# Graph attention and experts: three pairs and two single windows a step in place of four pairs

**Trace summary.** The page is one execution under the profiler, slowest core; times in us unless marked ns, Lnnn a source line. Parts: engine busy times, 40 slices in busy tenths (PEclk is TensorE's granted clock), DMA queues, the critical chain, the costliest instruction groups (busy, mean ns, idle before and its releaser), DMA issues. The chain is left out here.

```text
span 4918.5 us, 71899 instructions
## 1 busy us (share of the span) xinstructions
PE 3227.2 (66%) x12879; PEld 2382.4 (48%) x12880; DVE 2845.3 (58%) x7388; ACT 1673.4 (34%) x3669; POOL 3437.1 (70%) x3727
## 2 busy tenths in 40 slices
PE   6566666666666666664666666666666666649993
PEld 5444444444444444443444444444444444427672
DVE  6656556556555655655565665566566566544444
ACT  4333333333333333322333343343333333312222
POOL 5777777777777777766777777777777777737323
PEclk8778777878777878776777777777777877769996
DMA  5555555555555555564555555555555555554225
GB/s 158 140 137 139 142 139 139 140 139 138 140 140 138 140 140 138 140 112 126 142 145 147 144 144 147 145 144 145 145 144 144 146 144 144 138 161 144 88 80 177
DMA packets 327512, 686.29 MB, mean 140 GB/s; under 512 B 78480, under 2 KB 154392, under 8 KB 327165
## 3 DMA queue, kind: packets, MB, share of 16 engines
q0 software_dynamic: 175456, 482.08, 37.4%
q1 hardware_dynamic: 151401, 203.05, 14.5%
q10 hardware_dynamic: 596, 0.53, 0.0%
HBM read 618.23 MB, written 75.11 MB: 141 GB/s over the span
## 5 line engine op out<-in xcount | busy, mean ns | idle before, releaser
L1084 POOL DMA_INDIRECT rows<-table,idx x3296 | 3116.6, 946 | 1014.7 <-issue 973.4
L1233 PE MATMUL bank<-rows,hit 128*128 128x260 f32 (+1 forms) x6656 | 2336.4, 514 | 1442.4 <-DVE acc L1343 1439.0
L1233 PEld LDWEIGHTS bank<-rows,hit 128*128 128x128 f32 x6656 | 1632.3, 258 | 1930.2 <-DVE acc L1343 1441.9
L1330 DVE TENSOR_TENSOR rows<-rows,bank 128x1024 f32<-128x1024 f32 x832 | 975.0, 1213 | 54.2 <-ACT rows L1119 54.2
L1316 DVE TENSOR_TENSOR arg<-rows,bank 128x32 f32<-128x32 f32 (+1 forms) x416 | 73.8, 177 | 1600.4 <-DMA rows<-table,idx 1600.1
L1116 ACT ACTIVATE arg<-arg 128x32 f32<-128x32 f32 (+1 forms) x416 | 91.0, 219 | 2507.9 <-DVE arg L1323 2507.9
L1343 DVE TENSOR_TENSOR acc<-acc,bank 128x260 f32 (+1 forms) x1664 | 698.7, 420 | 31.4 <-PE bank L1233 5.2
L1294 DVE TENSOR_TENSOR hit<-bank,dst_loc 128x256 f32<-128x256 f32 x1664 | 695.8, 419 | 0.0
L1110 ACT ACTIVATE hit_t<-gap,ones 128x1024 bf16<-128x1024 bf16 x416 | 477.6, 1148 | 44.6
L1103 ACT ACTIVATE gap<-loc,minus_node 128x1024 bf16<-128x1024 bf16 x416 | 476.4, 1145 | 12.2 <-DMA loc<-loc_row 12.0
L1220 PE MATMUL bank<-du,hit_t 128*128 x3328 | 313.2, 176 | 69.9 <-ACT hit_t L1110 62.6
(11 more groups left out here) (256 smaller groups left out, 2151.4 us busy)
## 6 DMA issues: line engine op xcount, KB each, us to landing
loc<-loc_row SPq DMA_DIRECT2D x416, 256.0 KB
rows<-table,idx POOLq DMA_INDIRECT x3296
sent<-zeros SPq DMA_DIRECT2D x208, 66.3 KB
xe<-sent SPq DMA_DIRECT2D x106, 128.5 KB
got<-back SPq DMA_DIRECT2D x96, 128.0 KB, 3.5
fw<-in_L_ffn_W SPq DMA_DIRECT2D x16, 512.0 KB, 9.0
table<-acc POOLq DMA_DIRECT2D x49, 130.0 KB
table<-acc SPq DMA_DIRECT2D x49, 128.5 KB
```

Of the source, the lines that this page charges most:

```text
L1084: pool.indirect_dma_start(rows[:, way, n, 0:R], None, table, bass.IndirectOffsetOnAxis(idx[:, way, n:n + 1], 0)).then_inc(rows_in[way], 16)
L1233: last = nc.tensor.matmul(sum_bank[m][:, 0:R], hit[:, way, n, :], rows[:, way, n, 0:R], start=(n == m * PAIR), stop=(n == (m + 1) * PAIR - 1))
L1330: nc.vector.tensor_tensor(r, r, weight[:, some, :].unsqueeze(3).to_broadcast([P, PIECE, H, D // H]), ALU.mult).then_inc(scaled, 1)
```

**Starting point.**

| | before |
|---|---|
| time, median of 3 runs | 4921.01 us (4920.12 to 4923.51) |
| the profiled execution: its own time, its span | 4920.26 us, 4918.5 us |
| busy: TensorE, VectorE, ScalarE, GpSimd | 3227.2, 2845.3, 1673.4, 3437.1 us |
| steps a layer, items a step | 208, 8 |
| gathers in the edge phases (L1084), busy time of one | 3296, 946 ns |
| first and last gather of the edge phases (L1084) begin at | 134.2 us, 4312.5 us |
| mean granted TensorE clock | 0.793 of 2.4 GHz |

**Reference program.**

```python
def reference(x, src, dst, ...):            # x 6250 x 256; 200,000 edges, sorted by dst
    x = x + gat(gat(layernorm(x)))          # two graph attention layers, 4 heads and 1, elu between
    x = x + moe(layernorm(x))               # 8 experts, the best two of each row

def gat_layer(x, W, a_src, a_dst, b):       # the edges and a loop on every node
    h = (x @ W).reshape(n, heads, -1)
    e = leaky_relu(al_s[src] + al_d[dst], 0.2)     # al_s, al_d: h times a_src, a_dst
    ex = exp(e - segment_max(e, dst)[dst])
    return segment_sum(h[src] * ex / segment_sum(ex, dst)[dst], dst) + b

def moe(x):
    probs = softmax(x @ gate_w + gate_b)
    return sum of the two largest probs times (gelu(x @ W1[e] + b1[e]) @ W2[e] + b2[e])
```

**Patch.** A step holds three pairs (items 0 to 5) and two single items (6 and 7), each single one with a tile of its own: five sums a step instead of four. The tiles' items are no longer rounded up to even numbers, and a layer has 202 steps. The five sums rotate over the same four PSUM banks. Planning works out, for each tile, how many of its items go to pairs, with one more small product. The shift phases gather three steps. The tiles' riding work lags by three turns, not four. The gate's bias is a third matmul of the gate's product instead of an addition in the routing. The two expert results of a row lie in adjacent rows of `back`, and one DMA a tile loads both.

```diff
-PAIRS = (WINDOWS + NT - 1 + NT) // 2
-STEPS = -(-2 * PAIRS // (SETS * ST)) * SETS
+STEPS = -(-(WINDOWS + NT - 1) // (2 * ST)) * 2
+PAIRED = 6
+UNITS = ((0, 1), (2, 3), (4, 5), (6,), (7,))
+HALVES = ((0, 1), (2, 3, 4))
-AHEAD = 2
+AHEAD = 3
 # start_phase, rank_tiles on VectorE; the rest of the plan moves to pair_items, a tile later
+                    done.then_wait(ts(allowed[:, :], items_to[:, 1:2], PAIRED / 2.0 / ST, 0.5 / ST - 0.5, ALU.mult, ALU.add))
+                    done.then_wait(nc.vector.tensor_single_scalar(allowed[:, :], allowed[:, :], ROUND, ALU.add))
+                    done.then_wait(nc.vector.scalar_tensor_tensor(excess[:, :], allowed[:, :], -ROUND, most[:, 1:2],
+                                                                  ALU.add, ALU.subtract))
+                    ts(excess_diag[:, :], kp.ident[0:NT, 0:NT], excess[:, :], None, ALU.mult).then_inc(excess_ready, 1)
+                def pair_items():
+                    dve.wait_ge(excess_spread, 1)
+                    done.then_wait(tt(under[:, :], less[:, 0, :], kp.bank[4][0:NT, 128:128 + NT], ALU.mult))
+                    done.then_wait(nc.vector.tensor_reduce(least[:, 0:1], under[:, :], AX.X, ALU.min))
+                    done.then_wait(tt(least[:, 1:2], least[:, 0:1], excess[:, :], ALU.min))
+                    done.then_wait(tt(paired[:, :], most[:, :], least[:, :], ALU.add))
+                    done.then_wait(nc.vector.tensor_single_scalar(paired[:, :], paired[:, :], 2.0, ALU.mult))
+                    done.then_wait(tt(single_to[:, :], items_to[:, :], paired[:, :], ALU.subtract))
...
 # edge_phase
-    HALF = ST // PAIR // 2
-    LAG = 4
+    SUMS = len(UNITS)
+    LAG = 3
 # TensorE
-                    for m in range(half * HALF, (half + 1) * HALF):
-                        if not number(s) or s >= 1:
-                            pe.wait_ge(added, (s - 1) * 2 * HALF + m + 1)
-                        for n in range(m * PAIR, (m + 1) * PAIR):
-                            last = nc.tensor.matmul(sum_bank[m][:, 0:R], hit[:, way, n, :], rows[:, way, n, 0:R],
-                                                    start=(n == m * PAIR), stop=(n == (m + 1) * PAIR - 1))
+                    for m in HALVES[half]:
+                        if not number(s) or s * SUMS + m >= 4:
+                            pe.wait_ge(added, s * SUMS + m - 3)
+                        for n in UNITS[m]:
+                            last = nc.tensor.matmul(sum_bank[(way + m) % 4][:, 0:R], hit[:, way, n, :], rows[:, way, n, 0:R],
+                                                    start=(n == UNITS[m][0]), stop=(n == UNITS[m][-1]))
...
+                    if not first_layer:
+                        last = nc.tensor.matmul(side[:, 0:EXPERTS], kp.ones[0:1, :], gate_bias[:, :], start=False, stop=True)
 # VectorE, in a step
                     if far:
                         make_hit(s + 2, later, 3)
+                    if follows:
+                        add_sum(s - 1, way - 1, 4, tiles)
                     if ahead:
                         for piece in range(PIECES):
                             scale_rows(s + 1, nxt, piece)
 # expert_phase
-                dve.wait_ge(gb_in, 16)
-                done.then_wait(tt(fb.logits[:, :, :], fb.logits[:, :, :], over_t(gb[:, :]), ALU.add))
 # combine_phase
-                    for a in range(2):
-                        sp.dma_start(got[0:few(t), j, a, :], kp.back[bass.ds((t + a * NT + SLOT_TILES) * P, few(t)), :]).then_inc(got_in[j], 16)
+                    sp.dma_start(got[0:few(t), j, :, :],
+                                 kp.back[bass.ds((2 * t + SLOT_TILES) * P, 2 * few(t)), :].rearrange(
+                                     "(p a) d -> p a d", a=2)).then_inc(got_in[j], 16)
```

More of the change, by code:

```diff
@@ L51 @@
 BIG = 1.0e30
-ROUND = float(1 << 23)
+ROUND = float(3 << 22)
 SLOT_TILES = (2 * N + EXPERTS * (P - 1)) // P
@@ L176, in build @@
             fb.loads = fb.sem("ffn_weights_in")
[L177 removed]
+            expert_phase(nc, keep, fb, fw1, fw2, fb1, fb2)
             combine_phase(nc, keep, fb, out)
@@ L224, in start_phase @@
         low = b.sb("low", [P, NT + 1], F32)
-        item = b.sb("item", [P, BLOCKS], F32)
+        single = b.sb("single_item", [P, 1], F32)
+        single_2 = b.sb("single_item_of_two", [P, ST - PAIRED], F32)
         below = b.sb("below", [rows, NT + 1, SPLIT], F32)
@@ L230, in start_phase @@
         length = b.sb("length", [NT, NT + 1], F32)
-        even = b.sb("even_length", [NT, NT + 1], F32)
+        half = b.sb("half_length", [NT, NT + 1], F32)
         key = b.sb("key", [NT, NT + 1], F32)
[L233 to L236, removed]
+        less = b.sb("less", [NT, 3, NT], F32)
+        rank = b.sb("rank", [NT, 1], F32)
+        items_to = b.sb("items_to", [NT, 2], F32)
+        most = b.sb("most_pairs_to", [NT, 2], F32)
+        allowed = b.sb("allowed_pairs", [NT, 1], F32)
+        excess = b.sb("excess", [NT, 1], F32)
+        excess_diag = b.sb("excess_diag", [NT, NT], F32)
+        under = b.sb("excess_under", [NT, NT], F32)
+        least = b.sb("least_excess", [NT, 2], F32)
+        paired = b.sb("paired_to", [NT, 2], F32)
+        single_to = b.sb("single_to", [NT, 2], F32)
+        place_of = b.sb("low_and_offsets", [NT + 1, 3], F32)
         tile_id = b.sb("tile_id", [NT, 1], F32)
         by_rank = b.sb("tile_by_rank", [NT, NT], F32)
-        item_row = b.sb("item_row", [NT, BLOCKS * P], F32)
         past = b.sb("item_past", [NT, BLOCKS * P], F32)
-        within = b.sb("item_within", [NT, BLOCKS * P], F32)
+        within = b.sb("item_within", [NT + 1, BLOCKS * P], F32)
         tile_f = b.sb("tile_f", [P, BLOCKS], F32)
@@ L282, in start_phase @@
         items_placed = b.sem("items_placed")
+        place_set = b.sem("place_columns_set")
+        excess_ready = b.sem("excess_ready")
+        excess_spread = b.sem("excess_spread")
         within_ready = b.sem("within_ready")
@@ L310, in start_phase @@
         place = lambda t: XSETS if t == NT - 1 else t % XSETS
+        by_step = lambda a, r: a[0:r, :].rearrange("t (s n) -> t s n", n=ST)
         with nc.Block() as block:
@@ L324, in _ @@
                                allow_small_or_imprecise_dtypes=True).then_inc(const_done, 1)
-                nc.gpsimd.iota(item[:, :], [[P, BLOCKS]], base=0, channel_multiplier=1,
-                               allow_small_or_imprecise_dtypes=True).then_inc(const_done, 1)
+                nc.gpsimd.iota(by_step(within, NT + 1)[:, :, 0:PAIRED], [[PAIRED, BLOCKS * P // ST], [1, PAIRED]], base=0,
+                               channel_multiplier=0, allow_small_or_imprecise_dtypes=True).then_inc(const_done, 1)
+                nc.gpsimd.iota(by_step(within, NT + 1)[:, :, PAIRED:ST], [[ST - PAIRED, BLOCKS * P // ST], [1, ST - PAIRED]],
+                               base=0, channel_multiplier=0, allow_small_or_imprecise_dtypes=True).then_inc(const_done, 1)
                 nc.gpsimd.iota(low_key[:, 0:NT], [[P, NT]], base=0, channel_multiplier=0,
@@ L495, in rank_tiles @@
                                                                   ALU.mult, ALU.add))
-                    done.then_wait(ts(even[:, :], length[:, :], 0.5, 0.25, ALU.mult, ALU.add))
-                    done.then_wait(nc.vector.tensor_single_scalar(even[:, :], even[:, :], ROUND, ALU.add))
-                    done.then_wait(ts(even[:, :], even[:, :], -ROUND, 2.0, ALU.add, ALU.mult))
+                    done.then_wait(ts(half[:, :], length[:, :], 0.5, -0.25, ALU.mult, ALU.add))
+                    done.then_wait(nc.vector.tensor_single_scalar(half[:, :], half[:, :], ROUND, ALU.add))
@@ L499, in rank_tiles @@
+                    done.then_wait(nc.vector.tensor_single_scalar(half[:, :], half[:, :], -ROUND, ALU.add))
                     done.then_wait(ts(less[:, 0, :], key[:, 0:NT], key[:, NT:NT + 1], None, ALU.is_lt))
-                    done.then_wait(tt(less[:, 1, :], less[:, 0, :], even[:, 0:NT], ALU.mult))
-                    done.then_wait(nc.vector.tensor_reduce(rank[:, :], less[:, :, :], AX.X, ALU.add))
-                    done.then_wait(tt(end[:, :], rank[:, 1:2], even[:, NT:NT + 1], ALU.add))
@@ L503, in rank_tiles @@
-                    tt(place_of[:, 1:2], start[:, NT:NT + 1], rank[:, 1:2], ALU.subtract).then_inc(within_ready, 1)
+                    tt(less[:, 1, :], less[:, 0, :], length[:, 0:NT], ALU.mult)
+                    done.then_wait(tt(less[:, 2, :], less[:, 0, :], half[:, 0:NT], ALU.mult))
+                    nc.vector.tensor_reduce(rank[:, :], less[:, 0, :], AX.X, ALU.add)
+                    nc.vector.tensor_reduce(items_to[:, 0:1], less[:, 1, :], AX.X, ALU.add)
+                    done.then_wait(nc.vector.tensor_reduce(most[:, 0:1], less[:, 2, :], AX.X, ALU.add))
@@ new lines, in rank_tiles @@
+                    tt(items_to[:, 1:2], items_to[:, 0:1], length[:, NT:NT + 1], ALU.add)
+                    done.then_wait(tt(most[:, 1:2], most[:, 0:1], half[:, NT:NT + 1], ALU.add))
```

(99 more changed lines are left out.)

17 lines of the change are left out of this document (6 added, 11 removed).

**Forecast.** GpSimd's gather issue was taken to set the pace in both edge layers. Sum: 4921 - 120 + 11 (begin) + 2 (tails) + 5 (planning) - 3 (routing) - 8 (combining) = 4808 us, 8 in 10 between 4788 and 4830.

**Effect.** Run time went down by 2.6%.

The changed kernel takes 4792.78 us (median of 8 runs, 4790.9 to 4793.48) against 4920.29 us for the kernel before on the same chip (8 runs): ratio 0.974, 95% interval 0.9729 to 0.975, or 127.5 us less. Forecast were 4808 us, in a range of 4788 to 4830.

The account below looks back on a forecast made before the run.

Parts of the forecast that it names:

- 12 steps of 10.0 us: In the two edge layers, steps fall from 208 to 202 a layer, taking 120 us off GpSimd's path.
- a step's fifth sum costs nothing: In the edge layers' steps, VectorE idled 4.11 us for rows, so a fifth sum of 0.42 us adds no time.
- The strongest way to the other side: Edge steps: buffer freed so late that GpSimd waits 0.5 us in each of 404 steps, about 5010 us; called unlikely.
- The loss at the begin of the two layers: Third early step and fifth sum delay step 4's gathers: 6 us lost in layer 2, 5 in layer 1.
- the tails: From a layer's last gather to the next phase: 2 us longer, with one more tile to finish.
- Planning: Ahead of the window gathers, a dozen short dependent VectorE operations more: an estimated +5 us.
- routing: Routing loses the 2.33 us wait for the gate bias and one 0.56 us operation: -3 us.
- the combining stage: Final stage, DMA engines full at 338 GB/s: 2 KB rows and half the issues give an estimated 8 of its 70 us.

Follow-up runs that it names:

- the first four experiments: On one chip: changed kernel with 206 steps (0.9907), four sums (0.9729), two early steps (0.9703); kernel before with different padding rows (0.9967).

**Why the forecast of 4808 us came out 15 us high.**

The kernel is faster by 127.5 us, in the main because each of the two edge layers has 202 steps instead of 208, and a step costs what GpSimd needs to issue its eight gathers of 128 rows, 10.0 us. Another 16.5 us came from the end of the two layers, where padding no longer gathers one and the same row. The stretches from the first gather of step 4 to the last gather of a layer shrank from 2039.1 and 2039.2 us to 1978.3 and 1979.6 us, 120.4 us in all; the forecast had 12 steps of 10.0 us, 120. With 206 steps a layer and the rest as changed, the ratio to the kernel before rose from 0.974 to 0.9907, 83 us for eight steps.

The forecast said that a step's fifth sum costs nothing, as VectorE has slack, and in the time that held. The slack used was more than the add's 0.42 us: VectorE waited 1600.1 / 416 = 3.8 us a step for rows before and 1148.9 / 404 = 2.8 us after. A kernel with four sums in the same 202 steps, which puts item 7 into the sum of item 6, had a ratio of 0.9729 (0.9713 to 0.9745) against 0.974. TensorE has slack too: in that kernel its mean granted clock was 0.797 and in the changed one 0.761, at nearly the same time. The strongest way to the other side, buffers of rows freed so late that GpSimd waits in every step, did not happen: from step 4 on a gather follows every 1.25 us, as before. (The fifth sum waits for the first add of its own step, which VectorE does a turn later.)

The loss at the begin of the two layers was foreseen with its cause and put at 11 us; it is 15.8. A third step gathered in the shift phase, ahead of the edge phase, holds up the end of that phase; the edge phase's first sums come later, and the gathers of step 4 wait for them. With two early steps and the rest as changed, the kernel had a ratio of 0.9703, about 17 us faster than with three. The order of the fifth sum is only 2.8 us of the loss: by so much the four-sum kernel was quicker to step 4. The forecast let step 4 begin 51.7 us after the shift's first gather in layer 2 (2279.5 less 2227.81); it began after 53.8. Half of the 2 us is that the first add came later than assumed (51.8 us after that gather, not 50.7), half that the gather followed 2.0 us after the add, not 1.0.

The step that failed is the tails, the time from a layer's last gather to the next phase. The forecast had them 2 us longer, for one more tile to finish, and had no term for padding, the items that fill up a layer's last steps. They are 16.5 us shorter. In the kernel before, the 20 padding items of a layer all gathered row 0 of the table, and their steps came in 13 us apart instead of 10, so the last rows landed 10.8 us after their issue; in the changed kernel they land after 1.9 us. With the padding sources of the kernel before made different and nothing else, it took 16 us less (ratio 0.9967, 0.9955 to 0.998), its rows landed after 1.8 us, and its tails were 18.2 us shorter. Against that kernel the changed one's tails are 1.7 us longer, so the 2 us were about right. Fewer padding items are not the reason, since 37 of them a layer, in the changed kernel with 206 steps, made no long tail either: the new plan's padding reads the sources of real windows, by its code. It could be seen in the profile before: between 2180 and 2210 us the DMA engines were busy 0.80 of the time at 64 GB/s, against 0.53 at 139 GB/s in the running steps of that layer.

The small terms held in size. Planning costs 3.9 us (forecast 5), routing saves 3.1 (3), the combining stage 8.6 (8). The first of these is the least sure: the time to the first early gather was 112.5 to 115.9 us in the five traces with the new plan and 107.7 and 108.9 us in the two with the old. For the combining stage, the forecast named longer pieces and half the issues together; with one load a tile of two pieces that lie apart the stage took 75.3 us (one run), against 81.8 and 73.2, so the halved issues are some three quarters of it. The forecast took the DMA engines to be full there; they were so only in part of that stage: their mean share was 0.71 before. The median time from issue to landing is 3.5 us for a load of 128 KB and 5.2 us for one of 256 KB, so 1.8 us would be left at no bytes, by a straight line. That is a rough estimate, since other runs of the 256 KB load had medians of 4.1 to 5.0 us. The Trainium skill, in "DMA: Bandwidth & Descriptors", section "Anatomy of one DMA — SWDGE (gpsimd) path", gives each DMA of GpSimd a fixed 2.0 us beside its bytes. These loads come from the sync engine and several are under way at once, but the traces agree in kind: with one larger load in place of two the stage was shorter.

In all: 129.8 us less by the spans of the two profiled executions, where the terms of the forecast make 113. The tails account for 18.5 us of the difference between the two, planning for 1.1, the experts, the combining stage, the steps and routing together for 2.0, and the slower begin takes 4.8 off again.

**What to carry to other kernels.**

When one engine issues at a fixed pace and the others have slack, count its issues: work that the others can do in exchange for fewer of them is free up to their slack. Padding whose results are masked away still costs its reads: look at which addresses it reads, and spread them. Work moved ahead of a phase boundary pays only while it ends before what else holds that boundary; behind that, it moves all that follows.

**What the runs showed of the hardware.**

Gathers of 128 rows that are all the same row were served slower than they were issued: the DMA engines were busy 0.96 to 1.00 of the time at 91 and 79 GB/s, against 0.49 at 132 and 140 GB/s for the random rows just before, and a step of eight came in 13 us after the last where GpSimd issues it in 10. With padding of 128 different rows the engines were busy 0.49 and 0.39 of the time at 121 and 107 GB/s. Which part of the path from memory makes them slow the runs don't tell.

An indirect DMA of 128 rows keeps GpSimd busy for 946 ns (948 in the first four experiments) with 0.30 us between two, whether the rows are 1040 or 1028 bytes, and also where all 128 are the same row. The Trainium skill, in "DMA: Bandwidth & Descriptors", section "Latency and other measured facts", puts the time to the first byte of a DMA that GpSimd issues at about 1 us, for the emission on GpSimd. The 946 ns of busy time agree with that; when the first byte moved, no run here shows.
